# Value products of an attention block in sets of eight blocks instead of four, with twenty slots of weights instead of twelve

## The chip, the cores and the metric

The kernel runs on one core of a Trainium2 chip. The metric is the device time of one execution in microseconds (us). The core has TensorE (PE in the profile; PEld is its weight load), VectorE (DVE), ScalarE (ACT), GpSimd (POOL) and SyncE (SP), which issues the DMAs here. Each engine works through its own instructions in order, and the engines wait for one another by semaphores.

## The reference, cut to what matters

The network turns two images of 64 x 64 pixels and 64 channels into 4096 tokens each (a per-pixel 3 x 3 filter), adds 77 text tokens, applies a phase-memory layer and then a feed-forward layer that holds the costly part, a causal attention over all 4173 tokens:

```
q = einsum('bnsd,neod->bneso', sx, wq)      # 2 batches, 4 heads, 4 experts, d = 16
k = einsum('bnsd,nod->bnso', sx, wk)
v = einsum('bnsd,nod->bnso', sx, wv)
scores = einsum('bnesd,bntd->bnest', q, k) * d ** 0.5 + causal
att = softmax(scores, axis=-1)
qkv = einsum('bnest,bntd->bnesd', att, v)
```

Four experts share one head's keys and values. Gates, two layer norms and small products follow.

## The kernel before, in words

The tokens are padded to 33 tiles of 128. The attention is a loop of 8 turns (batch times head), each over the lower triangle of 33 x 33 blocks: 561 blocks (i, j) of 128 queries by 128 keys for all 4 experts, so 512 columns. For a block three products are made:

- **maxes**, line 1157: queries times keys (48 rows, on the lower half of the array's rows) into one of two double banks `ps_max`. VectorE reduces up to 1024 columns at a time to maxima (line 1088). This pass works on rows ahead of the scores, since a row's maxima are split by GpSimd (lines 994 to 1000), turned by a small product (**bias**, line 1170) and copied by ScalarE into the queries (line 1043) before the row's scores can start.
- **scores**, line 1178: keys times queries with the maxima subtracted inside the product (51 rows, the upper half of the array's rows) into a bank of `ps_ring`, a ring of four banks (`RING = 4`). ScalarE takes the exponential of the bank (line 1039) and writes `prob[:, n % NP, :]`, one of `NP = 12` slots.
- **values**, line 1191 (the step `av`): the weights in `prob` times a 32-column slice of the values, over all 128 rows and in fp32, which the trace shows as two matmul records per block. The output goes to one of four column quarters of the array, `quadrant(i, j)`, by the number of the block modulo 4, and is summed over a row i in a bank of the ring that stays held (`sums`) from the row's first block to its last. The blocks are taken in `groups` of four, one for each quarter, so that the four products run side by side.

When a row's last block has had its values product, ScalarE copies the sums (line 1051), TensorE turns them (**fold**, line 1198), VectorE adds the four quarters (line 1102) and inverts the denominator (line 1106), and GpSimd scales (line 1004).

Scores and maxes are on different halves of the array's rows and run at the same time; values, folds and bias take whole columns of it and are ordered after what ran on the halves. The order of all these steps on every engine is fixed when the kernel is built, by class `Plan` (from line 767): a list of estimated durations (line 772, in ns: `VALUES` for a group, `SWITCH` for a change between halves and whole) and a loop that takes at each point the step that can start first. A values group is ready when the exponential of its last block is done. It is taken when both other streams would wait longer than `NEAR = 300`, when a set of conditions on the room before the next max chunk holds (`FAR = 400`), or when it is `crowded`: as many scores out as there are slots less one. A score may not be planned before the group that used its slot is through (line 806), and ScalarE waits for that group by a semaphore (line 1038). TensorE waits for the exponential of the group's last member once, ahead of the group, and signals once, behind it. A fold's sum is put into VectorE's order behind the max reductions that were planned before it. Queries and keys are loaded by SyncE as the scores of earlier rows are through; this is not touched.

Of the kernel before, what the change touches and what calls it, by code (L numbers as in the profile page):

```python
# [46 lines left out]
def build(nc, x, txt, packed, out):  # L47
# [13 lines left out]
    with top:  # L61
        def sb(stack, name, shape, dt=fp32):
            return stack.enter_context(nc.sbuf_tensor(name, shape, dt))
# [249 lines left out]
        HALF = BATCH * FEAT  # L313
# [349 lines left out]
        BIAS = 2 * HD  # L663
# [6 lines left out]
        with ExitStack() as st:  # L670
# [13 lines left out]
                return g % QSLOTS, g // QSLOTS + 1, len(range(g % QSLOTS, QGROUPS - 1, QSLOTS))  # L684

            vhead = sb(st, "vhead", [P, TILES, 32])
            NP = 12
            prob = sb(st, "prob", [P, NP, BANK])
            osum = sb(st, "osum", [P, 2, BANK])
            identb = sb(st, "identb", [P, P], bf16)  # L690
# [63 lines left out]
            blocks = [(i, j) for i in range(TILES) for j in range(i + 1)]  # L754
            first = {i: i * (i + 1) // 2 for i in range(TILES + 1)}
            total = len(blocks)
# [4 lines left out]

            SHORT = first[3]
            quadrant = lambda i, j: j if i < 3 else (nblock[(i, j)] - SHORT) % 4
            groups = [blocks[first[i]:first[i + 1]] for i in range(3)] + [blocks[n:n + 4] for n in range(SHORT, total, 4)]
            group_of = {b: g for g, members in enumerate(groups) for b in members}

            class Plan:
# [1 line left out]

                HALF, SWITCH, VALUES, FOLD, BIAS, DIAGONAL = 219, 95, 866, 440, 220, 120
                COPY, EXP, ROWMAX, SUM, SPLIT, SIGNAL, THROUGH = 480, 480, 150, 480, 1100, 150, 200
                SOON, NEAR, FAR = 60, 300, 400

                def __init__(self, rows, with_weights):
# [8 lines left out]
                    upper = lower = now = scalar = vector = 0.0  # L785
# [9 lines left out]
                    def take(use):  # L795
                        b = bank()
                        self.bank_of[use], self.use_before[use], before[b] = b, before[b], use
                        return b

                    def score_from():  # L800
# [3 lines left out]
                        if (i, False) in self.order and (i, False) not in bias_at:  # L804
                            return never
                        if n_score >= NP and group_of[blocks[n_score - NP]] not in group_at:
                            return never
# [22 lines left out]
                    while True:  # L830
# [5 lines left out]
                        room = starts["chunk"] - base  # L836
                        crowded = n_group < len(groups) and n_score - nblock[groups[n_group][0]] >= NP - 1
                        if ready and (room > self.FAR or crowded or whole and not (ready[0] == "av" and room < self.NEAR)):
# [5 lines left out]
                        if kind == "score":  # L844
                            i, j = blocks[n_score]
                            step = (kind, i, j, False)
                            b = take(step)
                            now, upper, lower = start, start + self.HALF + (self.DIAGONAL if i == j else 0), max(lower, start if whole else 0.0)
# [5 lines left out]
                        elif kind == "chunk":  # L854
                            n, row, k, item, c = chunks[n_chunk]
                            now, upper = start, max(upper, start if whole else 0.0)
                            lower = start + sum(m[4] for m in item.chunks[c]) * self.HALF / BANK + (self.DIAGONAL if item.last and c == 0 else 0)
                            self.steps.append((kind, row[0], (k, c), row[1]))
                            whole = False
                            n_chunk += 1  # L860
                            if c == len(item.chunks) - 1:
                                vector = max(vector, lower + self.THROUGH) + 62 + 1.048 * item.columns
                                read_at[n] = vector + self.SIGNAL
                                self.steps.append(("max", row[0], k, row[1]))
                                if n_chunk == len(chunks) or chunks[n_chunk][1] != row:
                                    vector += self.ROWMAX
                                    self.steps.append(("rowmax", row[0], 0, row[1]))
                                    split_at[row] = vector + self.SPLIT
                                self.steps += divide
                                divide = []  # L870
                        else:
                            now = max(base + (0 if whole else self.SWITCH), start)
                            whole = True
                            if kind == "bias":
                                row = rows[n_bias]
                                step = (kind, row[0], 0, row[1])
                                b = take(step)
                                upper = lower = now + self.BIAS
                                scalar = max(scalar, upper + self.THROUGH) + self.COPY
                                bias_at[row] = free_at[b] = scalar + self.SIGNAL  # L880
                                self.steps.append(step)
                                n_bias += 1
                            elif kind == "fold":
                                step = (kind, n_fold, 0, False)
                                b = take(step)
                                upper = lower = now + self.FOLD
                                vector = max(vector, upper + self.THROUGH) + self.SUM
                                free_at[b] = vector + self.SIGNAL
                                self.steps += [step] + divide
                                divide = [("invert", n_fold, 0, False), ("scale", n_fold, 0, False)]  # L890
                                n_fold += 1
                            else:
                                for i, j in groups[n_group]:
                                    if j == 0:
                                        held[take(("sums", i))] = True
                                upper = lower = now + self.VALUES
                                group_at[n_group] = upper + self.THROUGH
                                self.steps.append((kind, n_group, 0, False))
                                for i, j in groups[n_group]:
                                    if i == j:  # L900
                                        b = self.bank_of[("sums", i)]
                                        scalar = max(scalar, upper + self.THROUGH) + self.COPY
                                        self.steps.append(("read", i, 0, False))
                                        sums_at[i] = free_at[b] = scalar + self.SIGNAL
                                        held[b] = False
                                n_group += 1
# [5 lines left out]
            with nc.Block() as block:  # L912
# [117 lines left out]
                def _(act):  # L1030
                    def follow(plan):
                        for step in plan.steps:
                            kind, i, j, is_next = step
                            if kind == "score":
                                n = nblock[(i, j)]
                                act.wait_ge(qk_mm, n + 1)
                                if n >= NP:
                                    act.wait_ge(av_mm, group_of[blocks[n - NP]] + 1)
                                nc.scalar.activation(prob[:, n % NP, :], ps_ring[plan.bank_of[step]][:, :], ACT.Exp,  # L1039
                                                     scale=float(HD) ** 0.5 / PRODUCT).then_inc(exp_done, 1)  # L1040
# [490 lines left out]
```

## Time and profile before

| | |
|---|---|
| time, median of 3 runs | 4063.12 us (4058.23 to 4066.38) |
| the profiled execution's own time | 4054.11 us |
| its span, first to last instruction | 4052.3 us |
| mean granted TensorE clock | 0.92 |
| busy: PE, DVE, ACT, POOL | 88%, 80%, 69%, 9% |

The attention loop fills about 3362 us of the span. "Busy" of an engine is the time in which at least one of its instructions is in flight; for PE that includes matmuls that lie in the pipeline, so that a high share does not say that the array is at its peak. A line of a timeline has the start in us, the duration, the engine, the line of the kernel, the operation, its output and input, how many equal instructions it joins, and in brackets the engine's idle time before it and who ended it.

### The profile page before, as it was taken

What the parts mean: (1) busy time and instruction counts of PE and PEld (TensorE: products, weight loads), DVE (VectorE), ACT (ScalarE), POOL (GpSimd) and SP (SyncE); (2) the same over time, 40 slices, a digit from 0 to 9 for tenths busy, and PEclk for the clock granted to TensorE, in tenths of its full rate; (3) what the DMA queues carried; (4) which work ended last, traced back from release to release, by engine and by line L of the source; (5) the groups of instructions that cost most, each with busy time, mean ns of one, the idle gap of its engine ahead of it and who ended that gap; (6) DMA issues with size and microseconds to landing.
All of it is one profiled execution on the core that took longest, in us unless ns stands there. A gap on an engine that the chain in (4) does not pass through costs nothing. (4 is left out here: it accounts for less than half of the span.)

```text
span 4052.3 us, 67013 instructions
## 1 busy us (share of the span) xinstructions
PE 3567.6 (88%) x23871; PEld 1233.7 (30%) x23871; DVE 3229.9 (80%) x3782; ACT 2797.4 (69%) x5310; POOL 371.8 (9%) x1426
## 2 busy tenths in 40 slices
PE   5496899999999999999999999999999999999813
PEld 1283322233223322232223222322232223322303
DVE  7347689877887789778986898789877987788786
ACT  3404478777777777777877788778877877787611
POOL 5000200010001000110011000100010001000000
PEclk8658799999999999999998999999999999999956
DMA  1103100000000000000000000000000000000001
GB/s 60 24 1 112 40 9 9 5 24 9 9 5 20 13 5 9 18 12 7 9 12 16 9 5 9 23 9 5 5 24 9 9 5 23 9 9 5 13 0 21
DMA packets 54344, 62.69 MB, mean 15 GB/s; under 512 B 21203, under 2 KB 48979, under 8 KB 52163
## 3 DMA queue, kind: packets, MB, share of 16 engines
q1 hardware_dynamic: 53987, 58.10, 4.9%
q8 instruction: 203, 3.33, 0.3%
q14 instruction: 154, 1.26, 0.1%
HBM read 41.67 MB, written 16.40 MB: 14 GB/s over the span
## 5 line engine op out<-in xcount | busy, mean ns | idle before, releaser
L1088 DVE TENSOR_REDUCE pmax<-ps_max 128x1 f32<-128x1024 f32 (+4 forms) x2398 | 2676.3, 1157 | 366.4 <-PE ps_max L1157 317.3
L1039 ACT ACTIVATE prob<-ps_ring 128x512 f32<-128x512 f32 x4488 | 2304.6, 609 | 495.3 <-PE ps_ring L1178 424.6
L1178 PE MATMUL ps_ring<-query,keys 51*128 51x512 f16 x4224 | 1385.4, 387 | 141.9 <-issue 35.3
L1191 PE MATMUL ps_ring<-prob,vhead 128*32 128x512 f32 x8976 | 1260.6, 630 | 0.1
L1157 PE MATMUL ps_max<-keys,query 48*128 48x512 f16 (+3 forms) x4800 | 1167.7, 346 | 6.0
L1178 PEld LDWEIGHTS ps_ring<-query,keys 51*128 51x128 f16 x4224 | 336.8, 94 | 1351.0 <-ACT prob L1039 1067.3
L1157 PEld LDWEIGHTS ps_max<-keys,query 48*128 48x128 f16 x4800 | 323.3, 94 | 215.0 <-DVE pmax L1088 146.7
L1191 PEld LDWEIGHTS ps_ring<-prob,vhead 128*32 128x32 f32 x8976 | 234.5, 111 | 350.4 <-ACT prob L1039 186.6
L1102 DVE TENSOR_REDUCE fsum<-ps_ring 128x68 f32<-128x272 f32 (+3 forms) x264 | 111.7, 423 | 225.5 <-PE ps_ring L1198 225.5
L1051 ACT ACTIVATE osum<-ps_ring 128x512 f32<-128x512 f32 (+3 forms) x264 | 157.5, 597 | 142.5 <-PE ps_ring L1191 141.4
L1043 ACT ACTIVATE query<-ps_ring 3x512 f16<-3x512 f32 x264 | 155.3, 588 | 123.6 <-PE ps_ring L1170 119.7
L1004 POOL TENSOR_TENSOR attn<-fsum,rden 128x64 f32 x264 | 77.2, 292 | 1722.3 <-DVE rden L1106 1722.3
L994 POOL CAST mpart<-nmax 128x4 bf16<-128x4 f32 x272 | 54.5, 200 | 1300.1 <-DVE nmax L1095 1300.1
L1198 PE MATMUL ps_ring<-con,osum 128*128 128x128 f32 (+3 forms) x1056 | 167.8, 281 | 6.4 <-ACT osum L1051 6.4
L1198 PEld LDWEIGHTS ps_ring<-con,osum 128*128 128x128 f32 (+3 forms) x1056 | 108.6, 140 | 181.8 <-issue 116.7
L1157 PE MATMUL ps_max<-ahead,query 48*128 48x128 f16 (+3 forms) x648 | 111.2, 288 | 23.8 <-DMA query<-queries_scratch 20.2
L1170 PE MATMUL ps_ring<-identb,mpart 128*32 128x128 bf16 x1088 | 113.2, 230 | 7.9 <-POOL mpart L1000 5.5
L1170 PEld LDWEIGHTS ps_ring<-identb,mpart 128*32 128x32 bf16 x1088 | 70.7, 99 | 130.3 <-ACT prob L1039 86.1
L1178 PE MATMUL ps_ring<-qlast,keys 51*128 51x512 f16 x264 | 89.7, 384 | 8.9 <-ACT prob L1039 4.8
L1372 PE MATMUL ps<-con,mix 128*128 128x128 f32 x33 | 7.4, 388 | 88.7 <-DVE mix L1300 88.4
L454 ACT ACTIVATE keyT<-ps 128x128 f32<-128x128 f32 x33 | 9.2, 278 | 99.4 <-PE ps L421 99.4
L1180 PE MATMUL ps_ring<-mask_r,mask_a 64*128 64x256 bf16 x264 | 75.1, 285 | 0.0
(200 smaller groups left out, 2044.1 us busy)
## 6 DMA issues: line engine op xcount, KB each, us to landing
query<-queries_scratch SPq DMA_DIRECT2D x402, 64.0 KB, 2.5
queries_scratch<-part SPq DMA_DIRECT2D x4, 2112.0 KB, 6.6
keys<-keys_scratch SPq DMA_DIRECT2D x36, 128.0 KB
keys<-keys_scratch SPq DMA_DIRECT2D x36, 64.0 KB
keys_scratch<-part SPq DMA_DIRECT2D x1, 2112.0 KB, 6.7
con<-packed_dram SPq DMA_DIRECT2D x1, 2068.0 KB, 9.6
x_sb<-x_dram SPq DMA_DIRECT2D x2, 1024.0 KB, 8.5
tokens_scratch<-acc SPq DMA_DIRECT2D x8, 256.0 KB, 2.0
```

The lines of the kernel that those rows point to most:

```text
L1004: nc.gpsimd.tensor_tensor(attn[:, i, bass.ds(h, 1), :].rearrange("p a (e f) -> p (a e) f", e=NE), fsum[:, i % 2, :, 0:HD], rden[:, i % 2, ...
L1039: nc.scalar.activation(prob[:, n % NP, :], ps_ring[plan.bank_of[step]][:, :], ACT.Exp, scale=float(HD) ** 0.5 / PRODUCT).then_inc(exp_done, 1)
L1043: nc.scalar.activation(queries_of(i)[BIAS:BIAS + 3], ps_ring[plan.bank_of[step]][BIAS:BIAS + 3, :].rearrange("p (e s) -> p e s", e=NE), AC ...
L1051: nc.scalar.activation(osum[0:k, i % 2, :], ps_ring[plan.bank_of[("sums", i)]][0:k, :], ACT.Copy)\
L1088: nc.vector.tensor_reduce(dst, src, AX.X, ALU.max).then_inc(max_read, 1)
L1102: nc.vector.tensor_reduce(fsum[:, i % 2, :, :], o[:, :, 0:HD + 1, 0:min(4, i + 1)], AX.X, ALU.add)\
L1157: last = nc.tensor.matmul(ps_max[n % 2][:, col0:col0 + w], queries_of(i)[UP:UP + TERMS3, e], source[UP:UP + TERMS3, key0:key0 + w], start= ...
L1170: last = nc.tensor.matmul(bank[BIAS:BIAS + 32, e * P:(e + 1) * P], mpart[:, n % 2, e * 32:(e + 1) * 32], identb[:, :], start=True, stop=True)
L1178: last = nc.tensor.matmul(o, keys[0:KM, j * P:(j + 1) * P], queries_of(i)[0:KM], start=True, stop=(j < i))
L1180: nc.tensor.matmul(o[:, :, 0:64], mask_a[0:UP, :], mask_r[0:UP, :, :], start=False, stop=False)
L1191: last = nc.tensor.matmul(bank[32 * q:32 * q + 32, :], vhead[:, jj, :], prob[:, nblock[(ii, jj)] % NP, :], start=(jj < 4), stop=(jj + 4 > ii))
L1198: last = nc.tensor.transpose(bank[:, e * P:e * P + k], osum[0:k, i % 2, e * P:(e + 1) * P], const("ident", 0, k, 0, k))
```

## The change

The blocks are put into groups of eight in place of four, beginning behind the first three rows as before, where a group is still one row. The quarter of a block stays its number modulo four, so a group gives each quarter two products, one after the other (two rounds). `NP` goes from 12 to 20 slots of 2 KB per partition. In the planner `VALUES` is now 216 for a block of a round, and a group's duration is `VALUES` times four times the rounds: 1728 for a full group, against 866 before. The waits and signals ahead of and behind a group are written as before, once for each group, so there are half as many.

```diff
-            NP = 12
+            NP = 20
             prob = sb(st, "prob", [P, NP, BANK])
...
             quadrant = lambda i, j: j if i < 3 else (nblock[(i, j)] - SHORT) % 4
-            groups = [blocks[first[i]:first[i + 1]] for i in range(3)] + [blocks[n:n + 4] for n in range(SHORT, total, 4)]
+            groups = [blocks[first[i]:first[i + 1]] for i in range(3)] + [blocks[n:n + 8] for n in range(SHORT, total, 8)]
             group_of = {b: g for g, members in enumerate(groups) for b in members}
...
-                HALF, SWITCH, VALUES, FOLD, BIAS, DIAGONAL = 219, 95, 866, 440, 220, 120
+                HALF, SWITCH, VALUES, FOLD, BIAS, DIAGONAL = 219, 95, 216, 440, 220, 120
...
-                                upper = lower = now + self.VALUES
+                                upper = lower = now + self.VALUES * (4 * -(-len(groups[n_group]) // 4))
                                 group_at[n_group] = upper + self.THROUGH
```

## Rows read from the trace of the kernel before

**Rows 1.** The page's busy table and its two lines of clock and load.
```profile
PE 3567.6 (88%) x23871; PEld 1233.7 (30%) x23871; DVE 3229.9 (80%) x3782; ACT 2797.4 (69%) x5310; POOL 371.8 (9%) x1426
...
PEclk8658799999999999999998999999999999999956
```

**Rows 2.** Busy time by stretch: all engines, clock, DMA; the loop, then one turn.
```profile
450.00:3812.00 3362.00, 3192.73 (x22288) 1000.67 (x22284) 2788.52 (x3166) 2612.47 (x5022) 297.81 (x1333) 0.97 0.04 11
...
2130.00:2550.00 420.00, 401.26 (x2787) 125.81 (x2787) 348.68 (x396) 326.78 (x628) 36.30 (x164) 0.96 0.04 11
```

**Rows 3.** Who waited for whom: total us, times, longest.
```profile
PEld ps_ring L1178 <- ACT prob L1039: 1117.6, 2001, 1.7
ACT prob L1039 <- PE ps_ring L1178: 424.6, 672, 2.4
DVE pmax L1088 <- PE ps_max L1157: 317.3, 512, 6.1
DVE fsum L1102 <- PE ps_ring L1198: 225.5, 128, 3.5
```

**Rows 4.** Groups of instructions by line, of the whole span.
```profile
L1039 ACT ACTIVATE prob<-ps_ring 128x512 f32<-128x512 f32 x4488 | 2304.6, 609 | 495.3 <-PE ps_ring L1178 424.6 <-PE ps_ring L1181 65.5
L1191 PE MATMUL ps_ring<-prob,vhead 128*32 128x512 f32 x8976 | 1260.6, 630 | 0.1
```

**Rows 5.** Timeline: a single group of four within a row, and the next.
```profile
2356.35 2.06 ACT L1039 ACTIVATE prob<-ps_ring 128x512 f32<-128x512 f32 x4 [0.32 <-PE ps_ring L1178]
...
2357.00 0.39 PE L1178 MATMUL ps_ring<-query,keys 51*128 51x512 f16 x1
...
2357.32 1.06 PE L1191 MATMUL ps_ring<-prob,vhead 128*32 128x512 f32 x8
...
2358.32 0.39 PE L1157 MATMUL ps_max<-keys,query 48*128 48x512 f16 x1
...
2358.74 1.57 ACT L1039 ACTIVATE prob<-ps_ring 128x512 f32<-128x512 f32 x3 [0.33 <-PE ps_ring L1178]
...
2359.56 1.07 PE L1191 MATMUL ps_ring<-prob,vhead 128*32 128x512 f32 x8
```

**Rows 6.** Timeline: two groups back to back, and the score behind them.
```profile
2304.94 1.92 PE L1191 MATMUL ps_ring<-prob,vhead 128*32 128x512 f32 x16
2306.80 0.39 PE L1178 MATMUL ps_ring<-query,keys 51*128 51x512 f16 x1
```

**Rows 7.** Busy by stretch, 2.45 us from the start of the ten full-clock pairs of a turn.
```profile
2153.36:2155.81 2.45, 2.45 (x22) 0.84 (x22) 1.78 (x4) 1.09 (x2) 0.29 (x1) 1.00 0.00 0
...
2527.05:2529.50 2.45, 2.45 (x25) 0.98 (x24) 1.01 (x1) 2.36 (x5) 0.61 (x3) 1.00 0.00 0
sum 24.50, PE 24.50 PEld 8.43 DVE 16.57 ACT 13.42 POOL 3.58; mean PE 2.45 PEld 0.84 DVE 1.66 ACT 1.34 POOL 0.36
```

**Rows 8.** The same, 1.59 us from the start of every second single group (48).
```profile
2145.73:2147.32 1.59, 1.59 (x14) 0.37 (x13) 1.59 (x3) 1.49 (x4) 0.29 (x1) 1.00 0.00 0
...
2545.11:2546.70 1.59, 1.59 (x18) 0.54 (x20) 0.49 (x1) 0.88 (x2) 0.00 (x0) 1.00 0.24 46
sum 76.32, PE 76.32 PEld 22.54 DVE 67.07 ACT 53.75 POOL 4.81; mean PE 1.59 PEld 0.47 DVE 1.40 ACT 1.12 POOL 0.10
```

**Rows 9.** Timeline of TensorE: the first and the last of six slow pairs of a turn.
```profile
2161.88 2.49 PE L1191 MATMUL ps_ring<-prob,vhead 128*32 128x512 f32 x13
...
2459.91 3.56 PE L1191 MATMUL ps_ring<-prob,vhead 128*32 128x512 f32 x16
2463.40 0.67 PE L1198 MATMUL ps_ring<-con,osum 128*128 128x128 f32 x4
```

**Rows 10.** Busy and clock around the last of them.
```profile
2459.50:2459.75 0.25, 0.25 (x3) 0.00 (x0) 0.25 (x1) 0.25 (x2) 0.00 (x0) 1.00 0.00 0
2460.25:2460.50 0.25, 0.25 (x4) 0.00 (x0) 0.25 (x2) 0.25 (x2) 0.00 (x0) 0.50 0.00 0
2463.25:2463.50 0.25, 0.25 (x5) 0.10 (x2) 0.00 (x0) 0.00 (x0) 0.00 (x0) 0.56 0.00 0
```

## The prediction, on record before the changed kernel had run

> **What bounds the kernel now.** I read the busy table first [rows 1]: no engine is full, PE shows 88%, DVE 80%, ACT 69%. Then the stretches [rows 2]: the attention loop takes 3362 of the 4052.3 us, and in one turn of about 420 us DVE is busy 348.7 us (83%) and ACT 326.8 (78%), while PE shows 401. So the loop is a ring of three engines: DVE works 349 us a turn and idles 71, and a turn gets longer or shorter by what happens to those 71. The list of waits [rows 3] says who waits: PE's weight load for a score waits for ACT to empty a bank (1118 us in all, cheap in itself), ACT waits for scores (425 us), DVE waits for max chunks (317 us) and for folds (226 us). PE is thus not short of array time for most of the loop; it is late for the other two at certain places. The timeline shows which [rows 5]: a values group starts at 2357.32 and the next score and max chunk are issued at 2358.32, 1.00 us later. In between PE feeds neither ACT nor DVE; both live on what lies in the banks. ACT idles 0.33 us and starts again at 2358.74, 0.42 after the issue.
>
> The question is therefore how long PE may stay away, and how often. The change halves how often and nearly doubles how long.
>
> **The counts.** A turn has 561 blocks. Before: 3 groups, one for each of the first rows, and 555 / 4 = 139. After: 3 and 70. So 69 joins a turn. Some joins exist already: in one turn (2134 to 2557) I count 16 places where two groups run without anything between them, ten at the full clock [rows 7] and six with the clock at half for part or all of the pair (the first and the last of them: [rows 9]). New joins: 69 - 16 = 53 a turn, 424 in the 8 turns. These pairs of before are the nearest picture of a group of eight.
>
> **What a join saves on PE.** A single costs 1.00 us from its start to the next issue [rows 5], a pair 2306.80 - 2304.94 = 1.86 [rows 6]. Two singles are 2.00, so a join saves 0.14 us of PE: one way into whole columns and out of it, with its wait and signal. If all of it came through to the end: 424 x 0.14 = 59 us.
>
> **What a join costs ACT and DVE.** ACT can have at most three score banks in hand (four in the ring, one held by the sums), DVE two banks of 1024. I compare equal stretches that begin with the group and end 0.59 us behind the next issue, when both have been fed again. Ten pairs, 2.45 us each [rows 7]: DVE busy 1.66, so idle 0.79; ACT 1.34, idle 1.11. Singles, 48 of them, 1.59 us each [rows 8]: DVE 1.40, idle 0.19; ACT 1.12, idle 0.47. A pair against two singles: DVE 0.79 - 0.38 = +0.41, ACT 1.11 - 0.94 = +0.17. The saved 0.14 is already inside, as the stretches have their real lengths. The work of both engines is unchanged, so idle time added is time added, as far as it isn't taken from a wait that would have come anyway. The two engines must come out alike; I take their mean, 0.29 us: 424 x 0.29 = 123 us. The ends: 0.17 gives 72 us; the upper end is worked for the middle of a long row. T = 0 is the first issue behind a group. The first exponential starts at 0.42 and each takes 0.51 (2.06 / 4, [rows 5]). Three scores go out at once, each further one when an exponential ends, so the eighth goes out at 0.42 + 5 x 0.51 = 2.97; the group follows 0.32 later, as from 2357.00 to 2357.32 [rows 5], and takes 1.86: a cycle of 5.15 us for eight blocks. In groups of four the same rows show 2.24 us from group to group (2357.32 to 2359.56), and 2.39 for the one ahead of it; twice their mean is 4.63. So +0.52 a join, 424 x 0.52 = 220 us. I don't take it, since many of the joins will lie at row ends, where bias, copy of the sums and fold make a gap anyway and the planner likes to put values.
>
> **What twenty slots give.** Eight behind a full group before (12 - 4), twelve after (20 - 8): a planner that may choose the place of a group within 12 - 3 = 9 blocks instead of 8 - 3 = 5. Scores wait for their banks and not for slots in the long rows: the ring allows three ahead and neither number is near. Nothing in the waits is a wait of exponentials for values (L1039 waits for L1178 in nearly all of its 495 us, [rows 4]). I cost it at nothing; if it lets each row's groups fall into the gap at the row end, it is the fast rival below. The small rows 3 to 7 now get groups that hold three of the four banks at once (blocks 14 to 21 end row 4, hold row 5, open row 6); that is three groups a turn, and I cost it at nothing too, as ACT's copy of the ended sum frees one bank 0.6 us behind the group.
>
> **Fold waits.** DVE's 226 us for folds [rows 3] come where a fold stands behind a values group in PE's order and ahead of max reductions in DVE's. There are as many folds after (33 a turn), each behind a group of double length where the row ends in one. The rows of pairs above hold such folds already, so no term of its own.
>
> **The clock.** The page's clock line stands at 9 in the loop and not at full [rows 1], 0.97 in the mean [rows 2]. Six of the sixteen pairs ran in a half-clock stretch: the last of them took 3.56 us instead of 1.92 [rows 9], and the clock stood at 1.00 just ahead of it, fell to 0.50 (1.2 of 2.4 GHz) as it began and rose at its end [rows 10]. The same places do it in every turn (I followed the pairs through all eight). Ahead of each lies a stretch of scores and maxes alone, paced by ACT, of 3.6 us or longer. In groups of four most such stretches are 1.3 to 2.6 us; in groups of eight they are 3.3 us (2.97 + 0.32) or more everywhere. So more pairs should run at half clock. At the old share, 6 of 16, it would be 20 of the 53 new ones a turn; at none, zero. I take 9 a turn, somewhat under half of that, since the usual stretch is just shorter than those that were followed by a fall: 9 x 8 x (3.56 - 1.92) = 118 us. Ends: 0 and 20 x 8 x 1.64 = 262 us.
>
> On this the Trainium skill speaks too, in "TensorE: Matmul & The Clock Gate", section "A second HAM failure mode: psum-queue depth-cycling": a kernel that cycles through PSUM banks leaves TensorE small idles between groups of matmuls, and its clock swings between half and full. By that rule this kernel should show such swings, and the trace agrees with its falls to 0.50.
>
> **The sum.** 4054.1 (the profiled execution) + 123 + 118 = 4295. The median of the three runs lies 9 us above the profiled execution, so 4304 for the median.
>
> **The rivals.**
>
> *A. Slower, clock untouched.* Only the idle time of the joins: 4054 + 123 + 9 = 4186. For it: ten of sixteen pairs kept the full clock. Against: the six come back in each turn.
>
> *B. Faster: the saved changes come through.* The mechanism is PE's way into whole columns and out of it, at 69 fewer places. It decides if the planner, with nine blocks of choice, finds for most groups a moment at which DVE and ACT have full banks, so that a group of eight costs them no more than two of four. Then 4063 - 59 = 4004. For it: PE shows 95% busy in the turn (401 of 420, [rows 2]), and the pairs at 2304.94 have their three groups inside an ordinary stretch. Against: DVE and ACT idle more at a pair in the mean rows [rows 7, 8], and a full ACT bank set is 3 x 0.51 = 1.5 us of work against 1.86 + 0.42 to be bridged.
> The Trainium skill gives this rival its ground in "TensorEngine Tiling (Array Packing)", section "Key Properties": changing the tiling mode drains TensorE. Halves (scores, maxes) to column quarters (values) is such a change, and this change has half as many of them; the 0.14 us a join fits.
>
> *C. Much slower.* Upper ends of both terms: 4063 + 220 + 262 = 4545. For it: 3.3 us of stretch in every cycle of the long rows.
>
> *D. No change.* The planner's new order gives at the row ends what the joins cost: 4063. It needs an accident of two sums of like size.
>
> **How the numbers follow.** Forecast (slower by joins and clock) 0.43; A 0.22; C 0.12; B 0.18; D 0.05. A measurement of this kernel tells 0.2% (8 us) from no change. Faster 0.18, within 0.2% 0.05, slower 0.77. The range leaves out the outer half of B (an order that gains nothing is likelier than one that gains all 59) and most of C: 4025 to 4450.
>
> **What would show it.** In the profile after: values matmuls in runs of sixteen records, about 70 a turn, and 1.86 us from start to next issue at the full clock; ACT's waits for L1178 up from 425 us and DVE's for L1157 up from 317 us; DVE's busy time unchanged at about 3230 us and its share below 80%; the loop's clock below 0.97 and more pairs of 3.5 us. The prediction is wrong in the join term if the summed idle of DVE in the loop (3362 - 2788.5 = 574 us, [rows 2]) doesn't rise by about 120 us ahead of any clock effect; wrong in the clock term if the loop's clock stays at 0.97 or rises. It would be wrong as a whole if the group to group distance in long rows were under 4.6 us for eight blocks.

## The result and the profile after

The changed kernel takes 4488.6 us (median of four runs, 4477.67 to 4495.2) against 4062.9 us before. The ratio is 1.1056, 95% interval 1.1038 to 1.1073: slower by 426 us. The forecast had the sign, but said 4304 us with a range up to 4450; the measured time lies above that range, and nearest to rival C (4545 us).

The page after, beside [rows 1]: busy table, and the clock by 40 slices.

```profile
PE 3964.7 (88%) x23868; PEld 1391.6 (31%) x23871; DVE 3213.2 (72%) x3782; ACT 2774.5 (62%) x5310; POOL 369.2 (8%) x1426
...
PEclk8657989799988989898979898989889988989766
```

VectorE and ScalarE do the same work as before (3213 against 3230 us, 2775 against 2797), but their shares fall by 8 and 7 points. TensorE's share is 88% both times, though the same matmuls fill 3965 us in place of 3568: in this kernel its share says nothing. The clock line, nearly all 9 before, now has many 8 and some 7.

The loop as one stretch, columns as in [rows 2]: length, busy time of PE, PEld, DVE, ACT, POOL, granted clock.

```profile
450.00:4255.00 3805.00, 3589.53 (x22288) 1159.01 (x22284) 2772.01 (x3165) 2590.24 (x5023) 294.51 (x1329) 0.89 0.04 10
```

3805 against 3362 us: all of the loss is here (443 us). DVE's idle time in the loop goes from 574 to 1033 us, and the clock from 0.97 to 0.89. Summed over stretches of 10 us (time not granted, doubled, as the lower level is half the higher), the loop has 843 us at the half clock, against 208 before: 635 us more.

The waits after, for [rows 3]:

```profile
PEld ps_ring L1178 <- ACT prob L1039: 875.7, 2156, 0.8
DVE pmax L1088 <- PE ps_max L1157: 813.7, 533, 7.1
...
ACT osum L1051 <- PE ps_ring L1191: 479.0, 256, 3.7
ACT prob L1039 <- PE ps_ring L1178: 437.4, 368, 2.9
...
DVE fsum L1102 <- PE ps_ring L1198: 136.1, 48, 5.2
```

The wait of TensorE for ScalarE, the longest before, has shrunk (1118 to 876 us), and what the other two wait for TensorE has grown: DVE's for max chunks from 317 to 814 us, ACT's for a finished row of sums from 141 to 479 us. ACT's wait for the bias product grew too, from 120 to 227 us (on the page, not in the lines above). ACT's wait for scores hardly moved (425 to 437 us); the likely reason is that the copy of the sums stands ahead of the scores in ACT's order, so that the wait is booked there. DVE's wait for folds fell, from 226 to 136 us.

How a group of eight goes in a long row at the full clock, from the timeline of all engines (the view ends at 2523, so the last line holds only the first four records of its group, and ACT's line seven of its exponentials):

```profile
2511.71 1.92 PE L1191 MATMUL ps_ring<-prob,vhead 128*32 128x512 f32 x16
...
2514.93 4.03 ACT L1039 ACTIVATE prob<-ps_ring 128x512 f32<-128x512 f32 x8
...
2517.63 1.92 PE L1191 MATMUL ps_ring<-prob,vhead 128*32 128x512 f32 x16
...
2519.91 3.53 ACT L1039 ACTIVATE prob<-ps_ring 128x512 f32<-128x512 f32 x7 [0.95 <-PE ps_ring L1178]
2520.16 3.49 DVE L1088 TENSOR_REDUCE pmax<-ps_max 128x1 f32<-128x1024 f32 x3 [0.90 <-PE ps_max L1157]
2522.89 0.64 PE L1191 MATMUL ps_ring<-prob,vhead 128*32 128x512 f32 x4
```

The group at 2517.63 is followed by the next at 2522.89: 5.26 us for eight blocks, where two groups of four took 4.63 [rows 5]. ACT had 2519.91 - 0.95 = 2518.96 as the end of its last exponential, 1.33 us after the group began: its banks were full, and yet they last 1.33 us of the 2.28 that it must bridge. DVE idles 0.90 us in the same gap.

Stretches of 2.45 us from the start of a group of eight, as in [rows 7], for the 39 groups between 2232 and 2674 that have the full clock in the whole of it: the first stretch and the sum of all. (These 442 us are most of a turn and no whole one; a turn now takes 474 to 478 us, against 420 to 423.)

```profile
2244.93:2247.38 2.45, 2.45 (x24) 0.76 (x24) 1.68 (x2) 1.00 (x3) 0.00 (x0) 1.00 0.00 0
...
sum 95.55, PE 95.47 PEld 31.26 DVE 55.75 ACT 40.92 POOL 12.36; mean PE 2.45 PEld 0.80 DVE 1.43 ACT 1.05 POOL 0.32
```

DVE idles 1.02 us and ACT 1.40 in each; two singles of before have 0.38 and 0.94 [rows 8]. Excess: 0.64 and 0.46, mean 0.55 us a join. The ten pairs of before had 0.41 and 0.17 [rows 7], mean 0.29.

In the same 442 us, 61 runs of values have sixteen records or more without a gap, and 18 of them ran at half clock for part or all of the run. In the whole loop it is 155 of 528 (18 to 20 a turn), against 43 of 136 pairs before (5 or 6 a turn). Three runs a turn are two groups of eight with nothing in between. The timeline shows one of the three, with what waits behind it, and the stretches around it show the clock (seventh number):

```profile
2260.19 4.79 PE L1191 MATMUL ps_ring<-prob,vhead 128*32 128x512 f32 x32
2263.33 0.60 ACT L1051 ACTIVATE osum<-ps_ring 128x512 f32<-128x512 f32 x1 [2.70 <-PE ps_ring L1191]
2264.90 0.66 PE L1198 MATMUL ps_ring<-con,osum 128*128 128x128 f32 x4
...
2265.60 0.44 DVE L1102 TENSOR_REDUCE fsum<-ps_ring 128x68 f32<-128x272 f32 x1 [4.08 <-PE ps_ring L1198]
```

```profile
2257.00:2259.00 2.00, 1.80 (x9) 0.47 (x7) 2.00 (x2) 2.00 (x6) 0.00 (x0) 1.00 0.04 8
2259.00:2261.00 2.00, 1.90 (x8) 0.33 (x11) 1.92 (x3) 1.64 (x4) 0.00 (x0) 0.53 0.00 0
2261.00:2263.00 2.00, 2.00 (x16) 0.52 (x12) 0.52 (x1) 0.00 (x0) 0.00 (x0) 0.61 0.00 0
2263.00:2265.00 2.00, 2.00 (x21) 0.46 (x14) 0.00 (x0) 0.60 (x1) 0.00 (x0) 1.00 0.00 0
```

What the engine did ahead of the fall is in the first of these rows: scores and maxes alone, issued at ACT's pace (it had done so since 2252.91, for 7.3 us). Such stretches have become more frequent: the loop before has 80 stretches of 3.6 us or more in which TensorE starts neither values nor bias nor fold, the changed loop has 256, and 43 of the 53 falls of before and 108 of the 162 falls after came in one of them or just behind it. The half clock then meets the values, the step during which the other two starve: ACT idles 2.70 us, DVE 4.08.

### The profile page after: what moved, and what is told of

Read it like the earlier page. It is cut to its first block and busy times, and to the rows that moved or that the text cites. A ratio compares the mean times of both kernels' runs of the same rounds, so it can differ in the third digit from the quotient of the medians.

```text
span 4493.4 us, 66914 instructions
## 1 busy us (share of the span) xinstructions
PE 3964.7 (88%) x23868; PEld 1391.6 (31%) x23871; DVE 3213.2 (72%) x3782; ACT 2774.5 (62%) x5310; POOL 369.2 (8%) x1426
## 5 line engine op out<-in xcount | busy, mean ns | idle before, releaser
L1178 PE MATMUL ps_ring<-query,keys 51*128 51x512 f16 x4224 | 1527.8, 401 | 181.8 <-ACT prob L1039 36.8
L1191 PE MATMUL ps_ring<-prob,vhead 128*32 128x512 f32 x8976 | 1332.2, 711 | 0.0
L1157 PE MATMUL ps_max<-keys,query 48*128 48x512 f16 (+3 forms) x4800 | 1222.0, 358 | 12.2 <-DVE pmax L1088 10.0
L1178 PEld LDWEIGHTS ps_ring<-query,keys 51*128 51x128 f16 x4224 | 360.0, 94 | 1332.4 <-ACT prob L1039 839.3
L1191 PEld LDWEIGHTS ps_ring<-prob,vhead 128*32 128x32 f32 x8976 | 287.9, 123 | 662.4 <-issue 497.9
L1157 PEld LDWEIGHTS ps_max<-keys,query 48*128 48x128 f16 x4800 | 343.9, 96 | 218.7 <-DVE pmax L1088 119.6
L1157 PE MATMUL ps_max<-ahead,query 48*128 48x128 f16 (+3 forms) x648 | 135.9, 342 | 26.2 <-DMA query<-queries_scratch 20.2
L1178 PE MATMUL ps_ring<-qlast,keys 51*128 51x512 f16 x264 | 110.1, 488 | 5.2 <-ACT prob L1039 1.9
L1157 PE MATMUL ps_max<-keys,qlast 48*128 48x512 f16 (+1 forms) x288 | 87.8, 402 | 0.1
L1162 PE MATMUL ps_max<-mask_r,mask_a 64*128 64x256 bf16 x272 | 81.4, 299 | 0.0
```

The lines of the kernel that those rows point to most:

```text
L1157: last = nc.tensor.matmul(ps_max[n % 2][:, col0:col0 + w], queries_of(i)[UP:UP + TERMS3, e], source[UP:UP + TERMS3, key0:key0 + w], start= ...
L1162: nc.tensor.matmul(o[:, :, 64:P], mask_a[UP:P, :], mask_r[UP:P, :, :], start=False, stop=False)
L1178: last = nc.tensor.matmul(o, keys[0:KM, j * P:(j + 1) * P], queries_of(i)[0:KM], start=True, stop=(j < i))
L1191: last = nc.tensor.matmul(bank[32 * q:32 * q + 32, :], vhead[:, jj, :], prob[:, nblock[(ii, jj)] % NP, :], start=(jj < 4), stop=(jj + 4 > ii))
```

## The experiments

Three theories went in. **J+C**: the loss is two terms, TensorE's longer absences (J) and the half clock (C). **S**: the twenty slots themselves cost time through the planner's order. **W**: the loss lies in that order and in waiting for the eighth exponential, not in the length of the absence. The ratio is taken against the kernel before as it ran beside each: 4053.5, 4054.6 or 4051.4 us, but 4062.9 beside the changed kernel. Differences from the changed kernel's 4488.6 us are therefore uncertain by some 10 us. "Loop" is the stretch of the attention loop in the profiled run, "half" the time at the half clock in it, summed over 10 us as above. For g8_wait4 the profiled run was the longest of its six (4506.6 us), so its two last numbers are high.

| kernel | median us | ratio (95%) | loop us | half us |
|---|---|---|---|---|
| before | 4062.9 | 1 | 3362 | 208 |
| changed | 4488.6 | 1.1056 (1.1038 to 1.1073) | 3805 | 843 |
| g4_s20 | 4127.7 | 1.0177 (1.0155 to 1.0198) | 3434 | 378 |
| g8_fill | 4309.0 | 1.0628 (1.0604 to 1.0653) | 3613 | 205 |
| g4_fill | 4105.5 | 1.0121 (1.0100 to 1.0143) | 3414 | 105 |
| g8_half | 4323.4 | 1.0654 (1.0618 to 1.0689) | 3631 | 919 |
| g8_half_fill | 4137.2 | 1.0196 (1.0171 to 1.0221) | 3456 | 317 |
| g4_fill5 | 4013.1 | 0.9896 (0.9867 to 0.9926) | 3318 | 79 |
| g8_s16 | 4450.6 | 1.0985 (1.0956 to 1.1013) | 3756 | 757 |
| g4_s10 | 4030.2 | 0.9938 (0.9916 to 0.9960) | 3347 | 165 |
| g8_wait4 | 4479.1 | 1.1048 (1.1027 to 1.1068) | 3820 | 919 |
| g8_fill5 | 4284.4 | 1.0563 (1.0540 to 1.0585) | 3600 | 243 |
| g4_s8 | 4191.5 | 1.0340 (1.0317 to 1.0363) | 3503 | 317 |
| g4_s10_fill5 | 4019.6 | 0.9916 (0.9896 to 0.9936) | 3327 | 104 |

### The slots alone (g4_s20)

```diff
-            NP = 12
+            NP = 20
```

> Groups of four as before, twenty slots instead of twelve. Theory J+C (the loss is made of TensorE's longer absences from scores and maxes, some 250 us, and of more time at the half clock, some 180 us): the slots do nothing by themselves, 4063 us within 20, loop clock 0.97. Rival S (the planner's order gets worse when scores may run further ahead): part of the loss shows here, 4120 us or more.

Measured: 4128 us, 74 us slower than before, clock 0.94 in the loop. S holds as a part of the loss, against my own theory, and the prediction had put the slots at nothing.

```profile
450.00:3884.00 3434.00, 3266.21 (x22291) 1031.18 (x22287) 2793.68 (x3167) 2609.31 (x5022) 297.31 (x1333) 0.94 0.04 11
```

The way of it is mostly the clock again: 378 us run at the half clock in place of 208. In the stretches of 10 us at the full clock throughout, eight blocks take 5.53 to 5.78 us here and 5.65 to 5.72 before, depending on where the stretches begin and on whether exponentials or values are counted, so no change shows there. The planner, free to go further ahead, puts its values differently: the loop now has 32 stretches of more than 6 us without values, bias or fold, where there was none, and the clock fell in or behind each of them.

### More work for the array (g8_fill, g4_fill, g8_fill5, g4_fill5)

```diff
+                                if since > 3:      # "fill"; since > 5 in "fill5"
+                                    nc.tensor.matmul(o, keys[0:KM, j * P:(j + 1) * P], queries_of(i)[0:KM], start=True, stop=True)
                                 last = nc.tensor.matmul(o, keys[0:KM, j * P:(j + 1) * P], queries_of(i)[0:KM], start=True, stop=(j < i))
```

`since` counts the scores behind the last step that takes whole columns. The copy goes into the bank that the real product then overwrites.

> The changed kernel, but every score product beyond the third behind a whole-array step is issued twice into the same bank, in time in which TensorE otherwise waits for ScalarE. It only adds array work, so the clock should fall less often. J+C: loop clock back to 0.96 or more and 4489 - 180 = about 4310 us. Rival C (nearly all of the loss is the half clock, of which the loop has 635 us more): about 4120 us. Rival J (only the absences count): clock may rise, the time stays at 4480 to 4520 us.

> The kernel before with the same doubled score products, as the control of what they cost by themselves. J+C: loop clock from 0.97 to about 1.0, 200 us at half clock gone at a quarter of a microsecond each: 4000 to 4040 us. Rival J: no gain or some 10 to 40 us slower from the added products, 4063 to 4100 us.

Measured: with groups of eight 4309 us, 180 less (174 by the ratios), half clock from 843 to 205 us. TensorE executed 2485 matmuls more than in the changed kernel and the kernel got faster. This is the test of the clock term: nothing was taken away, no order or wait was changed.

```profile
450.00:4063.00 3613.00, 3492.48 (x24780) 1183.72 (x24776) 2770.54 (x3168) 2609.39 (x5024) 297.63 (x1334) 0.97 0.04 10
```

Two more counts say that the copies act through the clock. The filled kernel has 304 of the stretches of 3.6 us or more, and only 4 falls in or behind them. And in the stretches of 10 us at the full clock throughout, eight blocks take 6.06 to 6.19 us in g8_fill and g8_fill5 and 6.10 to 6.16 in the changed kernel, so nothing else got faster.

The control missed: with groups of four the half clock fell from 208 to 105 us, but the time rose by 52 us. At the full clock throughout, eight blocks take 5.88 to 5.91 us with these 1549 copies and 5.65 to 5.72 without, so there the copies cost more than 103 us of full clock give back. The 180 us in groups of eight are net of whatever the copies cost there.

> The changed kernel with the score product issued twice only from the sixth of a stretch on: three copies in a stretch of eight, against five. If the copies act through the clock alone, the loop's clock comes back to 0.95 or more and the time to 4260 to 4330 us, a little under the 4309 of five copies where fewer copies suffice. If three are too few to hold the clock: 4340 to 4450 us.

> The kernel before with the score product issued twice only from the sixth score in a stretch on, so few are added and they stand where the clock was lost. If the half clock follows long stretches of scores without values: loop clock 0.98 or more and 4010 to 4050 us. If the added products cost more than the clock gives: 4055 to 4110 us.

Measured: 4284 and 4013 us. The copies that stand where a stretch gets long (1544 and 432 of them) do nearly as much for the clock as all (243 and 79 us left at half) and cost less. With groups of four this is faster than the kernel before by 1.0% (0.7 to 1.3). The loops of g4_fill5 and g8_fill5:

```profile
450.00:3768.00 3318.00, 3157.48 (x22725) 996.06 (x22720) 2790.59 (x3168) 2614.77 (x5024) 298.20 (x1334) 0.99 0.04 11
```

```profile
450.00:4050.00 3600.00, 3437.95 (x23836) 1151.93 (x23832) 2770.41 (x3168) 2600.04 (x5024) 297.67 (x1334) 0.97 0.04 10
```

The second row is what the change costs with the clock at its old mean of 0.97: 3600 against 3362, 238 us. It is joins, order, what the copies cost themselves, and 35 us more at the half clock.

The price of the half clock, per us of it, loop against loop: 44 / 129 = 0.34 (g4_fill5 against before), 205 / 600 = 0.34 (g8_fill5 against changed), 192 / 638 = 0.30 (g8_fill), 15 / 43 = 0.35 (g4_s10, below), 72 / 170 = 0.42 (g4_s20). The first three are net of the copies' cost, which is why g4_fill gives no price at all (52 us more for 103 us less at half). The last two have another order of steps, and count all of the difference as the clock's. More than 0.5 it can't be where only matmuls are stretched, since half of the time at the half level is work that the full level needs too. For the change: 635 x 0.34 = 216 us, 635 x 0.42 = 267 us by the run without copies.

### A shorter absence in the same order (g8_half, g8_half_fill)

```diff
-                                for ii, jj in members:
+                                for place, (ii, jj) in enumerate(members):
+                                    if place >= 4 and 4 <= jj and jj + 4 <= ii:
+                                        continue
...
-                                nc.vector.reciprocal(rden[:, i % 2, :], fsum[:, i % 2, :, HD]).then_inc(rec_done, 1)
+                                nc.vector.tensor_scalar(rden[:, i % 2, :], fsum[:, i % 2, :, HD], 1.0, None, ALU.add).then_inc(rec_done, 1)
```

> The changed kernel with the same planned order, waits and signals, but in the second round of a group the products that neither open nor close a sum are left out (their blocks are missing from the sums), and the denominators are an addition instead of a reciprocal. TensorE's absence falls from 1.86 to about 1.0 us for most of 65 groups a turn, the wait for eight exponentials and the order stay. J+C: 0.8 us x 60 x 8 = 380 us less, about 4060 to 4150 us. Rival W (the loss is in the order and in waiting for the eighth exponential, not in the length of the absence): 4350 us or more.

> The changed kernel with both edits: second-round products that neither open nor close a sum left out (their blocks are missing from the sums, the denominators are an addition), and the scores beyond the third issued twice. If absence and clock are two separate terms, taking both away should leave little of the loss: loop clock 0.95 or more, 4090 to 4160 us (4323 less about 180, plus nothing). Rival W (order and waiting for eight exponentials): 4250 us or more even now.

Measured: 4323 us, between the two expectations. The expectation was badly counted: only 30 of a turn's 70 groups lose their whole second round, the others keep a product or more of it, and one product lasts as long as four side by side. 30 x 8 = 240 rounds went, and 165 us with them, 0.69 us each, of 0.86 us that a round lasts (1.86 - 1.00, [rows 5, 6]).

```profile
450.00:4081.00 3631.00, 3395.89 (x19684) 1082.74 (x19680) 2770.38 (x3167) 2594.98 (x5023) 295.42 (x1332) 0.87 0.04 10
```

So an absence that is shorter by a round gives most of the round back, with order and waits as they were: the length of the absence counts, as J says, and W as the main cause doesn't hold. It is not the price of a join, since before the change these products were made too, in absences of their own. The clock got no better by it (919 us at half against 843; a likely reason is that fewer products are less for the array to do). With the copies on top, 4137 us: 172 us below g8_fill, the same step again. Both can be taken away one after the other and add up: 165 and 180 us alone, 351 together. What is left of the loss, 83 us, has 40 groups with a second round, 109 us more at the half clock than before, and the copies.

### The wait ahead of a group (g8_wait4)

```diff
-                                pe.wait_ge(exp_done, nblock[members[-1]] + 1)
-                                for ii, jj in members:
+                                for place, (ii, jj) in enumerate(members):
+                                    if place % 4 == 0:
+                                        pe.wait_ge(exp_done, nblock[members[min(place + 3, len(members) - 1)]] + 1)
```

> The changed kernel, with the wait for exponentials put ahead of each round (the fourth member's ahead of the first, the eighth's ahead of the second) and not once for all eight. The order is unchanged. Theory J+C: the planner puts a group where its exponentials are done, the wait is no term: within 15 us of 4489. Rival W: the group waits for its eighth exponential, 4300 to 4440 us.

Measured: 4479 us (4474 to 4507); the changed kernel had 4478 to 4495, and the ratios, 1.1048 and 1.1056, agree within their intervals. The wait for the eighth exponential is no term, in this order of steps.

### Other numbers of slots (g8_s16, g4_s10, g4_s8, g4_s10_fill5)

> The changed kernel with sixteen slots: eight are left behind a full group, as the kernel before had. Theory S (planning further ahead costs time through the early rows): some of the 65 to 75 us that twenty slots cost groups of four come back, 4400 to 4460 us. Rival: groups of eight need the room, scores stop for lack of slots, 4520 us or more.

> Groups of four with ten slots. If more slots let the planner put values groups together in pairs ahead of which the clock falls, fewer give fewer pairs: loop clock 0.97 or more, 4030 to 4070 us. If six blocks behind a group are too few, scores stop: 4090 to 4200 us.

> Groups of four with eight slots. Twelve gave 4054, ten 4030, twenty 4128 us. If fewer slots go on helping (values groups earlier, fewer pairs): 4000 to 4030 us. If four slots behind a full group stop the scores: 4080 us or more, with more waits of scores for exponentials and groups.

Measured: groups of eight with sixteen slots 4451 us, 38 less than with twenty (29 by the ratios); groups of four with ten 4030, with twelve 4055, with twenty 4128, with eight 4191 us. Fewer than twelve help a little (half clock 165 us), until at eight slots both the half clock (317 us) and the waits grow: DVE's wait for max chunks to 441 us, from 317.

```profile
DVE pmax L1088 <- PE ps_max L1157: 441.0, 589, 7.9
```

> The kernel before with ten slots and with the score product issued twice from the sixth of a stretch on. Both alone gave 24 and 41 us. If both act through the same lost clock, the sum is less than both: 3995 to 4015 us, loop clock 0.99. If they were independent: 3985 to 3995 us.

Measured: 4020 us (4014 to 4022). The two don't add: ten slots with the copies are no better than twelve with them (4013 us). That agrees with both acting on the same lost clock, but the figure lies above the whole range that was expected for it (3995 to 4015), and the half clock (104 us) is not below that of twelve slots with copies (79 us).

## Why the prediction was wrong

**The bound.** Right. The loop is a ring in which DVE and ACT wait for TensorE at values groups; the whole loss is in their idle time (DVE's rose by 459 us in the loop, which lost 443).

**The join term: mechanism right, size wrong.** I took 0.29 us a join from the ten pairs that the kernel before had, and measured after, in the same kind of stretch, 0.55. The prediction had that figure too: 0.52, worked from bank counts and the pace of the exponential, as an upper end that it didn't take. The step that failed is the choice between them. The likely reason, argued and not tested by a run, is that those pairs stood where the old planner had found room for them, and the 53 new ones a turn mostly can't stand there. The mid-row distance predicted at 5.15 us is 5.26. At 0.55 the prediction's own term is 424 x 0.55 = 233 us, and not 123.

If the joins that existed before are taken to cost 0.55 now too, in place of 0.29, it is 552 x 0.55 - 128 x 0.29 = 266 us. A count that needs no stretches gives the same size: at the full clock throughout, eight blocks take 6.10 to 6.16 us after and 5.65 to 5.72 before; the difference times the loop's 561 sets of eight is 213 to 286 us, with what the order costs in it.

A small misreading: the turn has 17 pairs and not 16, as the one at 2214.77 was left out. Its DVE and ACT are busy 1.68 and 1.43 us, so the mean stays, and new joins would be 416 and not 424. In three pairs of the turn a bias product stands among the values.

**The clock term: mechanism right, size wrong.** Predicted 118 us: nine more half-clock runs of values a turn at 1.64 us each. There were fourteen more (155 against 43 in the loop), some of them two groups long, and 635 us more at the half clock in all, for 216 to 267 us.

Two things were too small. First, the share of slow places, which I had cut to 9 of 53: it stayed nearly what it was, 43 of 136 before and 155 of 528 after. (Six slow pairs in every turn was a misreading: five are slow in all eight turns and the sixth in three.) Second, the price: fourteen at 1.64 us are 184 us, and the rest is what that count leaves out, the scores, maxes and folds that ran slow beside the values. The stretches that the prediction expected at 3.3 us or more "everywhere" are not everywhere, as bias and fold cut many short; the loop has 320 of them, 40 a turn.

The sentence of the Trainium skill that the prediction drew on ("TensorE: Matmul & The Clock Gate", "A second HAM failure mode: psum-queue depth-cycling") agrees with the runs: the clock swings between its two levels, and g8_fill, which changes nothing but the array's load between groups, takes 638 us at the half clock away.

**The slots: wrong.** "I cost it at nothing": twenty slots alone cost 74 us in groups of four, and four slots less give 29 to 38 us back in groups of eight. Groups of eight with twelve slots were not run. I had argued from waits for slots, of which there are none. But `NP` is also an input of a planner: `crowded` and the rule of line 806 use it, and the order changed with it. These 74 us are mostly not a third term beside the two: 170 us more at the half clock, at 0.34, are 58 of them, and no change of pace shows at the full clock. They are a cause of the clock's term.

**The sum.** The loop lost 443 us. With 216 to 267 us for the clock, joins and order are left with 227 to 176. The figures worked out for the joins by themselves, 233 to 266 us, are at the upper end or above, so the terms are of like size, and the split is known to some 50 to 100 us and no better. That 233 + 216 = 449 comes near to 443 is no proof: either figure could have been another of its range.

**Fold waits** fell by 90 us where I had put no change. A likely reason is that the wait only changed its name, since ACT now waits 479 us at the copy of the sums ahead of the fold; no run tests it.

**Rival B** fails: TensorE saves its way into whole columns and out of it (sixteen records take 1.92 us, as in [rows 6]), but the 59 us did not come through. The rule of the Trainium skill on draining ("TensorEngine Tiling (Array Packing)", "Key Properties") speaks of that cost; by the rows it is 0.14 us a join, which the waits of DVE and ACT outweighed. **Rival C** had the two upper ends, 220 and 262 us, and came nearest, 56 us too high. Its chance of 0.12 was too small: its join term was worked out from rows of the long rows' cycle, in which most of the new groups stand. Its clock term came out near the upper of the two measured values partly by luck, as it had 20 more half-clock runs of values a turn at 1.64 us and there were 14 that cost more.

## What to carry to other kernels

When one engine serves two others in turns, compare the length of its absence with what their buffers hold. Here three banks lasted 1.3 to 1.5 us of exponentials, and the merged piece, with the latency behind it, took 2.28; a merged piece that still fits was not tried. Instances of a pattern that a planner has already placed can be its best cases and a poor sample of what happens when the pattern is forced everywhere, as they were here; work the cycle of the common case by hand and take it seriously. A buffer count that a build-time planner reads is a scheduling parameter, not only capacity, so change it alone first. And where a clock can fall, count its time by stretches before and after: half of this loss was there, in a kernel whose TensorE showed the same 88% busy both times.

## What the runs showed of the hardware

Time at the half clock (1.2 of 2.4 GHz) cost this kernel 0.30 to 0.42 us per us by five pairs of runs, though TensorE waits for ScalarE all through the loop. Most falls of the array's clock (43 of 53 before, 108 of 162 after) came in or just behind longer stretches in which matmuls on parts of its rows were issued at the pace of another engine, although TensorE shows as busy for 1.80 of 2.00 us just ahead of one; and repeating such a matmul from the sixth of a stretch on, 432 times in all, took more than half of the lost clock back (208 to 79 us) and made the kernel before faster by 1.0% (4013 against 4055 us). I had not expected useless matmuls to pay. What exactly ahead of a fall decides on it stays open: in the kernel before, the pairs at 2318.71 and 2459.91 have eight scores and eight max chunks ahead of them each, and only the second met a fall, each the same in every turn.
